# Packing eight adjacency entries into a byte before they are turned, in a four-layer graph kernel

**Profile.** The page is one execution under the profiler, slowest core; times in us unless marked ns, Lnnn a source line. Parts: engine busy times, 40 slices in busy tenths (PEclk is TensorE's granted clock), DMA queues, the critical chain, the costliest instruction groups (busy, mean ns, idle before and its releaser), DMA issues. The chain is left out here.

```text
span 935.4 us, 14286 instructions
## 1 busy us (share of the span) xinstructions
PE 897.3 (96%) x5588; PEld 564.2 (60%) x5588; DVE 516.6 (55%) x1344; ACT 451.8 (48%) x699; POOL 117.3 (13%) x245
## 2 busy tenths in 40 slices
PE   1999999998999999999999999999999999999995
PEld 1899998997444554555455545587455555675553
DVE  5413433334986676676766777667433333461557
ACT  2554454546797787876967968754100000000000
POOL 0010101000100102211230122012200000010112
PEclk9999999999999999999999999999999999999999
DMA  9865464661010010010000000000000000000012
GB/s 311 324 225 238 161 262 164 237 202 25 19 10 13 1 12 1 1 12 0 1 12 1 7 1 1 4 2 1 1 1 1 1 1 0 1 1 1 23 46 79
DMA packets 21069, 56.15 MB, mean 60 GB/s; under 512 B 7693, under 2 KB 16523, under 8 KB 17931
## 3 DMA queue, kind: packets, MB, share of 16 engines
q1 hardware_dynamic: 21002, 55.24, 17.4%
HBM read 51.81 MB, written 3.42 MB: 59 GB/s over the span
## 5 line engine op out<-in xcount | busy, mean ns | idle before, releaser
L690 PE MATMUL sum<-adj_t,xs 128*128 128x256 fp8e4 (+1 forms) x1688 | 246.8, 292 | 0.0
L786 PE MATMUL sum<-zone,xs 128*128 128x512 f16 (+1 forms) x1092 | 232.0, 364 | 0.0
L690 PEld LDWEIGHTS sum<-adj_t,xs 128*128 128x128 f16 x1688 | 158.9, 98 | 45.1
L786 PEld LDWEIGHTS sum<-zone,xs 128*128 128x128 f16 x1092 | 106.7, 98 | 112.4
L769 PE MATMUL sum<-adj_t,xs 128*128 128x512 fp8e4 (+1 forms) x728 | 158.9, 364 | 1.2 <-DVE xs L1008 1.2
L1151 DVE TENSOR_TENSOR zone<-zone 128x1024 f16<-128x1024 f32 (+1 forms) x91 | 104.2, 1145 | 97.3 <-ACT zone L463 97.3
L439 ACT ACTIVATE adj_t<-quad 128x512 fp8e4<-128x512 bf16 x162 | 96.4, 596 | 98.7 <-PE quad L679 98.6
L463 ACT ACTIVATE zone<-zone 128x1024 f16<-128x1024 f32 (+1 forms) x91 | 90.2, 991 | 96.8 <-PE sum L786 84.6
L1141 DVE SCALAR_TENSOR_TENSOR zone<-zone,columns,adj_t 128x512 f32<-128x512 f32 (+1 forms) x182 | 120.8, 704 | 0.1
L769 PEld LDWEIGHTS sum<-adj_t,xs 128*128 128x128 f16 x728 | 71.0, 98 | 75.6 <-DVE xs L1008 1.5
L426 ACT ACTIVATE zone<-slb,columns 128x512 f32<-128x512 f32 (+1 forms) x182 | 114.6, 677 | 0.3
(11 more groups left out here) (145 smaller groups left out, 769.7 us busy)
## 6 DMA issues: line engine op xcount, KB each, us to landing
zone<-in_adj_dram SPq DMA_DIRECT2D x23, 1663.5 KB, 9.1
out_dram<-x SPq DMA_DIRECT2D x6, 512.0 KB, 2.9
x<-in_x_dram SPq DMA_DIRECT2D x2, 1280.0 KB, 7.8
zone<-in_adj_dram SPq DMA_DIRECT2D x2, 832.0 KB, 8.6
zone<-in_adj_dram SPq DMA_DIRECT2D x2, 831.5 KB, 11.8
slb<-sl_rows SPq DMA_DIRECT2D x6, 256.0 KB, 4.0
zone<-in_adj_dram SPq DMA_DIRECT2D x1, 1455.6 KB, 12.6
x<-in_x_dram SPq DMA_DIRECT2D x1, 640.0 KB, 10.6
```

The source lines that it names most:

```text
L690: ins = mm(bank[:, f, 0:width], parts[:, 2 * q + mi, part, f * P:(f + 1) * P], adj_t[:, 2 * q + mi, start:start + width], start=(is_first ...
L786: ins = mm(PA[:, f, 0:width], xs[:, 2 * q + mi, part, f * P:(f + 1) * P], wr[:, g % WRS, wpart, mi, 0:width], start=(q == 0 and mi == 0 an ...
```

**Timings so far.**

| | before |
|---|---|
| median of 3 runs | 937.55 us (937.29 to 938.1) |
| the profiled execution's own time | 937.54 us |
| its span in the trace | 935.4 us |
| TensorE matmuls busy | 897.3 us (96%) |
| VectorE busy | 516.6 us (55%) |
| ScalarE busy | 451.8 us (48%) |
| mean granted TensorE clock | 0.998 |
| first layer's matmuls | from about 20 us to 235 us |

**Reference program.**

```python
def _L0_gnn_ref(H, adj, W, b):
    H_ = jnp.einsum('nd,hde->hne', H, W)
    out = jnp.einsum('nm,hme->hne', adj, H_) + b[:, None, :]
    return jnp.transpose(out, (1, 0, 2)).reshape(H.shape[0], HEADS * DPH)

x = _layernorm(x + _L0_gnn_ref(x, adj, L0_gnn_W, L0_gnn_b), axis=-1)
x = _layernorm(x + _L1_gnn_ref(...), axis=-1)   # attention with exp, masked by adj != 0
x = _layernorm(x + _L2_gnn_ref(...), axis=-1)   # A @ hidden / column sums of A
x = _layernorm(x + _L3_gnn_ref(...), axis=-1)   # (adj + I), scaled on both sides by row sums
```

**Change tried.** The first two pairs go as before, except that their entries are kept as 2.0 in place of 1.0. From the third pair on ScalarE casts a whole row block to bytes of 0 or 1 (`cast_row`), into the place in `adj_t` where the last pair will stand; VectorE folds these, as 32-bit words, in three levels of shift and or, so that each byte holds eight entries of eight different blocks (`pack_row`); ScalarE copies the 512 bytes to 16-bit floats (`code_row`); TensorE turns eight blocks per pair (`turn_codes`), ScalarE copies them back to bytes (`take_codes`), and VectorE makes `adj_t` with one shift and mask for each bit: 0x40 is 2.0 as an 8-bit float (`unpack`). The factor 2 is taken out of scales elsewhere, where no instruction is added, but for one on GpSimd between the first and second layer. A row block's place in the buffer is free for the next load once it is cast. Loads of `bias3` and of the second left row are issued later, since their tiles hold codes in the first layer. VectorE's and ScalarE's work in the first layer is put in a new order.

```diff
     EPS = 1e-5
+    EDGE = 2.0
     XS = 2.0 ** 11
-    LN_WS = 15 * math.log(2.0)
+    XH = XS / EDGE
+    LN_WS = 14 * math.log(2.0)
+    DIRECT = 2
+    BITS = ((0, 0, 3, 0), (0, 3, 3, 4), (0, 6, 3, 2), (0, 9, 3, 6), (0, 12, 3, 1), (0, 15, 3, 5), (0, 18, 3, 3), (0, 21, 3, 7),
+            (3, 24, 1, 0), (3, 25, 1, 1))
+    EDGES = 0x40404040
     CUTS = (0, 10, 20, NB - 1)
...
+        adj_w, adj_b = adj_t[:, :, :].bitcast(I32), adj_t[:, :, :].bitcast(U8)
...
+        bytes_row = [adj_b[:, i * Q:(i + 1) * Q, NP - NARROW:NP] for i in range(2)]
+        words_row = [adj_w[:, i * Q:(i + 1) * Q, (NP - NARROW) // 4:NP // 4] for i in range(2)]
+        pack_w, pack_b = spill[:, :].bitcast(I32), spill[:, :].bitcast(U8)
+        two_bits, four_bits = pack_w[:, 0:384], pack_w[:, 384:576]
+        eight_w = [pack_w[:, 576 + i * P:576 + (i + 1) * P] for i in range(2)]
+        eight_b = [pack_b[:, 4 * (576 + i * P):4 * (576 + (i + 1) * P)] for i in range(2)]
+        codes_f = slb[:, 1, :].bitcast(BF16).rearrange("p (r m) -> p r m", r=2)
+        codes_t = turned[:, 0, :].rearrange("p (c n) -> p c n", c=4)
+        codes_b = bias3[:, :].bitcast(U8).rearrange("p (c n) -> p c n", c=4)
+        codes_w = bias3[:, :].bitcast(I32).rearrange("p (c n) -> p c n", c=4)
...
@@ -233,7 +252,10 @@
             sp.dma_start(x32[TAIL_A:TAIL, NB - 1, :], x[(NB - 1) * P + TAIL_A:N, :]).then_inc(x_loaded[2], 16)
             def row_block(k, lo=0, hi=N):
 
-                wait(sp, quad_done, Q * (k // 2 - 1) if k > 3 else 0)
+                if k < 2 * DIRECT + 4:
+                    wait(sp, quad_done, Q * (k // 2 - 1) if k > 3 else 0)
+                else:
+                    sp.wait_ge(cast_done, k - 2 * DIRECT - 3)
                 slot = (k + 2) % 4
...
@@ -283,10 +304,12 @@
 
             sp.wait_ge(prep_dve, 25)
             left_row(0)
+            sp.wait_ge(codes_turned, HALVES - DIRECT)
             left_row(1)
             sp.wait_ge(y_done, NB)
...
@@ -438,7 +463,28 @@
                 act.wait_ge(quad_done, k + 1)
                 a.activation(adj_t[:, 2 * q:2 * q + 2, h * NARROW:(h + 1) * NARROW],
                              turned[:, k % 2, 0:WIDE].rearrange("p (m n) -> p m n", m=2), ACT.Copy,
-                             saturate=False).then_inc(kept[k % 2], 1)
+                             scale=EDGE, saturate=False).then_inc(kept[k % 2], 1)
+
+            def cast_row(k):
+
+                slot = (k + 2) % 4
+                act.wait_ge(raw_loaded[slot], 16 * (k // 4 + 1 + (k == NB - 1)))
+                if k >= 2 * DIRECT + 2:
+                    act.wait_ge(packed, k - 2 * DIRECT - 1)
+                a.activation(bytes_row[k % 2], raw[:, slot, :].rearrange("p (c n) -> p c n", c=Q),
+                             ACT.Copy).then_inc(cast_done, 1)
+
+            def code_row(k):
+
+                act.wait_ge(packed, k - 2 * DIRECT + 1)
+                wait(act, codes_turned, k // 2 - DIRECT)
+                a.activation(codes_f[:, k % 2, :], eight_b[k % 2], ACT.Copy).then_inc(coded, 1)
+
+            def take_codes(h):
+
+                act.wait_ge(codes_turned, h - DIRECT + 1)
+                wait(act, unpacked, len(BITS) * (h - DIRECT))
+                a.activation(codes_b, codes_t, ACT.Copy).then_inc(codes_taken, 1)
 
             def take_zt0(h):
 
...
@@ -466,27 +510,35 @@
 
                 for q in range(0, 3):
                     x_high(xs, q, mxc[:, 3:4])
-                for k in range(0, Q * HALVES):
+                for k in range(0, Q * DIRECT):
                     h, q = divmod(k, Q)
-                    if h > 0 or k % 2 == 1:
+                    if k % 2 == 1:
                         keep(k)
                     if h == 0 and q + 3 < Q:
                         x_high(xs, q + 3, mxc[:, 3:4])
                     if h > 0 and q == 2:
                         take_zt0(h - 1)
-                    if h == HALVES - 1:
-                        if q == 0:
-                            act.wait_ge(prep_dve, 28)
-                            cap(GROUPS[0], GROUPS[1])
-                        if q == 3:
-                            exponentials(0)
-                        if q == 6:
-                            exponentials(1)
-                        if q == 9:
-                            high(0)
-                        if q in (8, 11):
-                            next_high(q // 3 - 2)
-                for q in range(2, 4):
+                    if h > 0 and q == 8:
+                        cast_row(2 * DIRECT)
+                cast_row(2 * DIRECT + 1)
+                for h in range(DIRECT, HALVES):
+                    code_row(2 * h)
+                    code_row(2 * h + 1)
+                    take_codes(h)
+                    if DIRECT < h < HALVES - 1:
+                        cast_row(2 * h + 2)
+                    take_zt0(h - 1)
+                    if h == DIRECT:
+                        cast_row(2 * h + 2)
+                    if h < HALVES - 1:
+                        cast_row(2 * h + 3)
+                act.wait_ge(prep_dve, 28)
+                act.wait_ge(cast_done, NB - 2 * DIRECT)
+                cap(GROUPS[0], GROUPS[1])
+                exponentials(0)
+                exponentials(1)
+                high(0)
+                for q in range(0, 4):
                     next_high(q)
 
             act.wait_ge(prep_dve, 8)
...
@@ -680,6 +731,17 @@
                                                   rawh[:, slots[j], m * P:(m + 1) * P, 1], idb[:, :])
                 ins.then_inc(quad_done, 1)
 
+            def turn_codes(h):
+
+                pe.wait_ge(coded, 2 * (h - DIRECT) + 2)
+                wait(pe, codes_taken, h - DIRECT)
+                if h == DIRECT:
+                    pe.wait_ge(kept[0], (Q * DIRECT + 1) // 2)
+                for j in range(2):
+                    for c in range(4):
+                        ins = nc.tensor.transpose(codes_t[:, c, j * P:(j + 1) * P], codes_f[:, j, c * P:(c + 1) * P], idb[:, :])
+                ins.then_inc(codes_turned, 1)
+
             def sum_step(bank, parts, q, start, width, is_first, is_last, between=None):
 
                 for mi in range(2):
...
@@ -721,14 +783,21 @@
             quads(1)
             for k in range(0, Q * HALVES):
                 h, q = divmod(k, Q)
-                if k + 2 < Q * HALVES:
+                if k + 2 < Q * DIRECT:
                     quads(k + 2)
                 if h == 0:
                     pe.wait_ge(xs_ready, q + 1)
                 if q == 0:
                     wait(pe, zt_ready, h - 1)
-                pe.wait_ge(kept[k % 2], k // 2 + 1)
+                if h < DIRECT:
+                    pe.wait_ge(kept[k % 2], k // 2 + 1)
+                else:
+                    pe.wait_ge(unpacked, len(BITS) * (h - DIRECT) + (min((2 * q + 1) // 3 + 1, 8) if q < Q - 1 else 10))
+                if DIRECT <= h < HALVES - 1 and q == {2: 11, 3: 8}.get(h, 6):
+                    turn_codes(h + 1)
                 sum_step(sums0[h % 2], xs, q, h * NARROW, NARROW, q == 0, q == Q - 1)
+                if h == DIRECT - 1 and q == Q - 1:
+                    turn_codes(h + 1)
                 if h > 0 and q == 4:
                     products0(h - 1)
                 if h == 4 and q == 7:
...
@@ -1012,8 +1081,39 @@
 
                 h, q = divmod(k, Q)
                 dve.wait_ge(quad_done, k + 1)
-                v.tensor_copy(adj_t[:, 2 * q:2 * q + 2, h * NARROW:(h + 1) * NARROW],
-                              turned[:, k % 2, 0:WIDE].rearrange("p (m n) -> p m n", m=2), saturate=False).then_inc(kept[k % 2], 1)
+                v.tensor_scalar(adj_t[:, 2 * q:2 * q + 2, h * NARROW:(h + 1) * NARROW],
+                                turned[:, k % 2, 0:WIDE].rearrange("p (m n) -> p m n", m=2), EDGE, None, ALU.mult,
+                                saturate=False).then_inc(kept[k % 2], 1)
+
+            def pack_row(k):
+
+                r, i = k % 2, k - 2 * DIRECT
+                words = words_row[r]
+                dve.wait_ge(cast_done, i + 1)
+                wait(dve, pack_part, 2 * i)
+                v.scalar_tensor_tensor(out=two_bits.rearrange("p (c n) -> p c n", c=6), in0=words[:, 6:12, :], scalar=1,
+                                       in1=words[:, 0:6, :], op0=ALU.logical_shift_left,
+                                       op1=ALU.bitwise_or).then_inc(pack_part, 1)
+                wait(dve, coded, i - 1)
+                wait(dve, packed, i)
+                dve.wait_ge(pack_part, 2 * i + 1)
+                v.scalar_tensor_tensor(out=four_bits, in0=two_bits[:, 192:384], scalar=2, in1=two_bits[:, 0:192],
+                                       op0=ALU.logical_shift_left, op1=ALU.bitwise_or).then_inc(pack_part, 1)
+                v.scalar_tensor_tensor(out=eight_w[r][:, 96:128], in0=words[:, 12, 32:64], scalar=1, in1=words[:, 12, 0:32],
+                                       op0=ALU.logical_shift_left, op1=ALU.bitwise_or)
+                dve.wait_ge(pack_part, 2 * i + 2)
```

(159 more changed lines are left out.)

**Predicted.** The prediction took TensorE, never waiting in steady state, to pace the first layer: 26.5 us of transposes saved, less 5 for the switch and 2 for stalls, plus 1.5 at the layer's end, gives 21 us, so 916.5 us, range 909 to 926.

**Outcome.** The edit saved 1.7% of the run time.

The changed kernel takes 921.26 us, median of 4 runs (919.37 to 922.89), against 937.83 us before (4 runs, 937.29 to 938.38): a ratio of 0.9825, 95% interval 0.9809 to 0.9841. It is faster by 16.6 us; 21 us were forecast, and 921.26 lies inside the range of 909 to 926. The fall is 1.75%: small, but clear of the spread of the runs.

A forecast was written before the change was run, and what follows sets the result against it.

The forecast's parts named there:

- The step that transposes cost 0.22 us of TensorE's time per step, 26.5 us in 11 pairs: First layer, last 11 pairs: 8 blocks turned in place of 52 save 2.4 us per pair, 26.5 us in all.
- The step that VectorE and ScalarE hold the added work beside the sums: First layer, per pair: ScalarE under 9 us and VectorE some 10.3 us fit beside 11.3 us of sums, VectorE narrowly.
- the price taken from the float row: VectorE's packing and unpacking: 704/512 = 1.375 ns a word, adding 4.3 us per pair.
- the allowance for handovers: VectorE, per pair: packing and unpacking add 4.3 us, with handovers about 5.3 us.
- The way to a slower kernel: VectorE's integer shifts at twice the float time or stalling on handovers: over 16 us per pair, about 945 us; slower 0.07.
- The step that the chain at the switch leaves a gap of 5 us: Switch to pair three: cast through first shift and handovers, 7.3 us, less 2.2 us head start, leave a 5 us gap.
- the link that was forecast: Switch to pair three: VectorE's first shift, 0.3 us, follows ScalarE's second copy, 1.0 us, in the serial chain.
- The allowance of 2 us for stalls: First layer: 2 us allowed for stalls, VectorE's fit being worse in pairs that also prepare weights and dots.
- the sum: Whole kernel: 26.5 - 5 - 2 + 1.5 = 21 us faster, so 916.5 us.
- The term for the end of the layer: End of first layer: 2.5 us copy wait goes, 1.2 us low-parts wait grows by about 1 us; 1.5 us gained.

**Why the prediction was right, and what it left out.**

**Why the time fell: TensorE turns 8 blocks per pair of row blocks in place of 52.** The first layer's pace was TensorE's, and transposes stood in its queue between the sums. Four of them cost it 0.22 us before and take 0.22 us in the changed kernel's groups of eight too (0.44 us for eight). In steady state a pair went from 15.98 to 13.52 us; ten pairs, between the same instructions, from 164.6 to 139.4 us. With 44 transposes of a constant put back into each pair, and packing, order and buffers left as changed, the pair was 15.98 us again and the kernel took 943.8 us, more than the 937.7 before. So the gain is the transposes' time. What came with it is small: with the transposes put back the ten pairs took 162.9 us and not 164.6, since a stall of 1.5 us in pair 13 of the kernel before, of unknown cause, is not there.

The page of the Trainium skill on the matrix engine (TensorE: Matmul & The Clock Gate, section "Wait — 56ns, not 53.3ns?") states 55 to 56 ns from one matmul of 128 columns to the next at full clock. The trace's transposes of 128 columns agree: 0.22 us for four.

**The step that transposes cost 0.22 us of TensorE's time per step, 26.5 us in 11 pairs, held.** A pair fell by 2.46 us, which is 27.1 us in 11. It was right to take the cost from one start to the next. By the recorded length of a group of four, 0.39 us, this term would have been 1.8 times too high, because a matmul's record overlaps the next one.

**The step that VectorE and ScalarE hold the added work beside the sums held.** VectorE was busy 24.42 of 36 us in the stretch where it had been busy 11.44, some 9.2 us in a pair of 13.5 (10.3 forecast, with handovers). An integer shift-and-or of 384 words took 554 ns and a shift-and-mask of 192 words 344 ns. Eight shifts and masks and two short ones took 2.37 us, 1.42 ns for each of 1,664 words, against 1.375 ns for a float operation of 512: for them the price taken from the float row was right within 4%. The packing of a row cost more than that price, four operations on 704 words in 1.34 us in place of 0.97; the allowance for handovers covered it. The cast of a row was 2.97 us (3.15 forecast). The way to a slower kernel, integer shifts at half that rate, did not occur.

**The step that the chain at the switch leaves a gap of 5 us held**: between the last sum of pair two and the first of pair three lie 5.2 us, in which TensorE ran eight transposes and waited 2.95 and 1.59 us. The second wait is put down in the trace to ScalarE's copy of the sums, which ended last (60.23); in the program TensorE waits there for VectorE's first shift and mask (ended 60.12), the link that was forecast. The allowance of 2 us for stalls held in size, in part by luck: it was meant for pairs in which VectorE has most to do, and the trace has 1.1 us in pair two, for a copy by VectorE that only the changed kernel leaves to it, and 0.9 us in pair six, for which it names no cause.

**What the sum left out: the clock behind the gaps.** TensorE's granted clock was 1.00 nearly everywhere before. In the changed kernel, after the 5.2 us in which TensorE had only eight transposes to do, it was 0.50 (1.2 GHz), and 40 sums took 7.17 us in place of 4.37. After 3.5 us of idling between the layers it was 0.64 on average over the next 4.8 us, and the span up to the fourth step of the second layer grew by 1.7 us. Together that is 2.8 + 1.7 = 4.5 us. With both gaps kept, but filled with matmuls whose result nobody reads, the clock stayed at 1.00 and the kernel took 916.5 us in place of 921.0. The forecast charged an idle stretch with its length alone; here the stretch at half clock behind it cost as much as half of the gap again. That is nearly the whole difference between 916.5 forecast and 921.3 measured. That the rest nearly cancels is luck: the profiled execution started 1.45 us slower and gained 1.3 us less than forecast at the end of the layer, but gained 0.6 us more by the transposes and lost the stall of 1.5 us.

The same page of the Trainium skill (section "What's actually happening") says that a gate passes "K out of every N clock pulses" by how busy TensorE has lately been, with the levels 1.2 and 2.4 GHz. The trace agrees on the levels: granted clocks of 0.50 and 1.00, with mixtures only in windows that span a change.

**The term for the end of the layer was sized wrong.** The forecast was that a 2.5 us wait for ScalarE's copy goes and that the wait for the low parts grows by about 1 us. The first is what the trace shows; the second grew from 1.24 to 3.52 us, by 2.3. So the term was 0.2 us and not 1.5. TensorE's way from the products of the last pair to the end of its sums shrank from 12.90 to 8.88 us, by 4.0. VectorE's chain behind the same products (residual, norm, masks, dot products, split of the weights), from its first instruction to the first low part, shrank only from 11.48 to 9.74 us, by 1.7. The difference is the wait. Work taken from TensorE in the last pair was not won, since VectorE's chain ended last there, as it had before. With the transposes put back the stretch from these products to layer two took 12.39 us, against 12.40 without them: TensorE's wait took them up.

**What to carry to other kernels.**

Ask of the engine that sets the pace what stands in its queue beside its main work, and price it from start to start; work moved from it to idle engines pays in full as long as these fit into its new, shorter round. Then look at the ends of the stretch: where it begins, the chain through the other engines is exposed once, and where it ends, a chain on another engine that shrinks less takes over. Charge a gap on TensorE of some microseconds not only with its length but also with the slow stretch that can follow (here behind 5.2 us, behind 3.5 us in two profiles of three, and not behind 2.5 or 2.2 us), and if it cannot be closed, fill it with matmuls that nobody reads: here that was worth 4.5 us for no work saved.

**What the runs showed of the hardware that was not expected.**

- The clock does not follow the length of a gap alone. After 3.52 us idle between the layers it fell in the changed kernel's profile, and after 3.51 us in a second profile of it; after 3.51 us in the profile of the kernel with only the first gap filled it did not (its first step of the second layer ran 215.71 to 217.44, 1.73 us, full pace), and neither did it after 2.17 us, with the transposes put back. What decides is open. Timed runs of the kernel with one gap filled lay from 916.5 to 918.3 us with mean clocks of 0.998 to 0.995; with both filled, from 916.3 to 916.9.
- Eight transposes in the middle of the 5.2 us at the switch (0.44 us of work between waits of 2.95 and 1.59 us) did not keep the clock up: it fell at about 59.2 us, behind them.
